# Making a band's 1/std on GpSimd instead of ScalarE and VectorE, in a deformable convolution with a mixture of experts

### What does this kernel compute?

```python
def _ln_t(v, eps=1e-05):
    m = jnp.mean(v, axis=-1, keepdims=True)
    s = jnp.var(v, axis=-1, keepdims=True)
    return (v - m) / jnp.sqrt(s + eps)
...
x = x + _L0_conv_ref(_ln_c(x), w_offset, b_offset, filt)   # bilinear sampling at learned offsets, times a mask
t = _to_tokens(x)
t = t + _L0_ffn_ref(_ln_t(t), gate_w, gate_b, W1, b1, W2, b2)
...
# in _L0_ffn_ref: probs = softmax(xf @ gate_w + gate_b); the two largest are kept as weights
h = jax.nn.gelu(xf @ w1 + bb1, approximate=False)
y = h @ w2 + bb2
acc + we[:, None] * y
```

### What does the change do?

GpSimd adds eps to the band's variance and raises the sum to the power -0.5, two operations on 128 x 1, at the head of each of its steps. ScalarE's square root and VectorE's reciprocal of the band go. ScalarE loads Gelu's table ahead of the flag, where it loaded the square root's, and the table loads between the loop and the first experts go.

```diff
@@ gpsimd, ahead of the work
+            nc.gpsimd.memset(minus_half[:, :], -0.5).then_inc(s.zeroed, 1)
...
+            def inverse_std(b, par):
+                pool.wait_ge(s.mean1_ready, b + 1)
+                nc.gpsimd.tensor_tensor(sd1[:, par:par + 1], mv1[:, par, 1:2], eps_t[:, :], ALU.add).then_inc(s.std1_ready, 1)
+                pool.wait_ge(s.std1_ready, b + 1)
+                nc.gpsimd.tensor_tensor(rs1[:, par:par + 1], sd1[:, par:par + 1], minus_half[:, :], ALU.pow
+                                        ).then_inc(s.rstd1_ready, 1)
@@ gpsimd, step of a band
                     known = isinstance(b, int)
+                    if not known or b >= 1:
+                        inverse_std(b - 1, 1 - par)
                     if not known or b + 4 < BANDS:
                         distances(b + 4, par)
...
                 stamp(BANDS - 1, 3)
+                inverse_std(BANDS - 1, 1)
                 send(0)
@@ scalar
-            def std_band(b, par):
-                act.wait_ge(s.mean1_ready, b + 1)
-                nc.scalar.activation(sd1[:, par:par + 1], mv1[:, par, 1:2], ACT.Sqrt,
-                                     bias=eps_t[:, :]).then_inc(s.std1_ready, 1)
...
-            act.wait_ge(s.warmed, 1)
-            nc.scalar.activation(warm[:, :], ones[:, :], ACT.Sqrt).then_inc(s.warmed, 1)
+            gelu_table(1)
             flag = is_far(act)
...
                     evacuate_samples(b, par, 0)
-                    if not known or b >= 1:
-                        std_band(b - 1, 1 - par)
                     evacuate_samples(b, par, 1)
                     evacuate_samples(b, par, 2)
...
                 evacuate_rows(1)
-                gelu_table(2)
                 gelu(0)
...
                 evacuate_rows(3)
-                std_band(BANDS - 1, 1)
-                gelu_table(3)
                 gelu(2)
...
-                    gelu_table(4)
+                    gelu_table(2)
@@ vector, normalise
-                dve.wait_ge(s.std1_ready, b + 1)
-                nc.vector.reciprocal(rs1[:, par:par + 1], sd1[:, par:par + 1]).then_inc(s.dve_rstd, 1)
-                dve.wait_ge(s.dve_rstd, b + 1)
+                dve.wait_ge(s.rstd1_ready, b + 1)
```

More of the change, by code:

```diff
@@ L107 @@
 N_EARLY = 2
-N_CLEARED = 11
+N_CLEARED = 12
 FIELD_CLEARED = 4
@@ L211, in program @@
         eps_t = sb("eps_t", [P, 1])
+        minus_half = sb("minus_half", [P, 1])
         ones = sb("ones", [P, 1])
@@ L320, in program @@
             "stats8 std8 rstd8 xn_ready xn_stored_first xn_stored_rest xnT_psum xnT_ready conv_psum conv_ready fold_psum "
-            "offs_ready mask_ready near_ready near_psum far_ready dve_stat8 dve_hat dve_stat dve_rstd dve_slow "
+            "offs_ready mask_ready near_ready near_psum far_ready dve_stat8 dve_hat dve_stat dve_slow "
             "pool_step dist_ready hat_ready hi_ready hat3_ready hatT_psum hatT_ready y_psum x_psum y_ready S_ready "
-            "win_0 win_1 win_2 win_3 samp_psum samp_act e_psum x1_ready std1_ready mean1_ready xn2_ready "
+            "win_0 win_1 win_2 win_3 samp_psum samp_act e_psum x1_ready std1_ready rstd1_ready mean1_ready xn2_ready "
             "t_psum xn2T_ready l_psum base_free base_loaded idx_ready gathered gsum_ready g_psum samp_slow "
@@ L659, in gather @@
                                 bass.IndirectOffsetOnAxis(idx[:, c4, k:k + 1], 0)).then_inc(s.gathered, 16)
+                    inverse_std(b, par)
                     at_least(pool, (s.scat_even, s.scat_odd)[par], (b // 2) * 32 if isinstance(b, int) else (b - par) * 16)
@@ L828, in _ @@
                                                  ).then_inc(s.samp_slow, 1)
-                        std_band(b, par)
                         evacuate_tokens(b, par)
@@ L832, in _ @@
                 evacuate_rows(1)
-                gelu_table(2)
-                act.wait_ge(s.warmed, 3)
-                nc.scalar.activation(warm[:, :], ones[:, :], ACT.Copy).then_inc(s.warmed, 1)
                 for i in range(5):
```

### What does the profiler show before the change?

The page is one execution under the profiler, slowest core; times in us unless marked ns, Lnnn a source line. Parts: engine busy times, 40 slices in busy tenths (PEclk is TensorE's granted clock), DMA queues, the critical chain, the costliest instruction groups (busy, mean ns, idle before and its releaser), DMA issues.

```text
span 352.5 us, 10443 instructions
## 1 busy us (share of the span) xinstructions
PE 301.7 (86%) x2603; PEld 266.2 (76%) x2603; DVE 253.2 (72%) x1080; ACT 215.4 (61%) x603; POOL 211.1 (60%) x313
## 2 busy tenths in 40 slices
PE   8999269999999999999999989988669979999400
PEld 6554168888888888888888878887669979999400
DVE  4894527788888888888888897767458654666574
ACT  2234526767676767676767666668386756777742
POOL 5111403367677767676767665647766777777750
PEclk9999759999999999999999999999898998999855
DMA  8956922222222222222222223311337433335945
GB/s 224 260 181 218 407 89 84 76 75 102 92 91 90 100 88 100 84 99 94 83 98 95 92 95 103 99 46 56 82 100 106 135 96 108 88 107 140 379 163 179
DMA packets 33404, 44.11 MB, mean 125 GB/s; under 512 B 5196, under 2 KB 24783, under 8 KB 33232
## 3 DMA queue, kind: packets, MB, share of 16 engines
q1 hardware_dynamic: 27664, 33.91, 31.0%
q0 software_dynamic: 4320, 8.43, 7.1%
q10 hardware_dynamic: 1376, 1.26, 1.1%
HBM read 30.12 MB, written 13.91 MB: 125 GB/s over the span
## 4 chain that ended last, share of the span: by engine, by line
PE 76%; ACT 8%; issue 8%; DVE 4%; POOL 2%; DMA 1%; POOLq 0%; ACTq 0%; DVEq 0%
PE bank L1543 20%; PE bank L1533 18%; PE bank L1603 10%; PE bank L1595 9%; ACT samp L780 6%; PE bank L1447 4%; PE bank L1480 4%; PE bank L1426 2%; PE bank L1587 2%; PE bank L1434 1%; POOL result L636 1%; PE bank L1553 1%; PE bank L1557 1%; DMA y_more<-result 1%; PE bank L1469 1%
## 5 line engine op out<-in xcount | busy, mean ns | idle before, releaser
L636 POOL DMA_INDIRECT result<-y,rows_in x71 | 70.9, 999 | 24.5 <-issue 16.8
L1543 PE MATMUL bank<-filt_sb,samp 128*128 128x128 f32 x576 | 76.6, 281 | 4.5 <-ACT samp L780 3.9
L1533 PE MATMUL bank<-S,xwin 100*128 100x144 f32 x512 | 80.0, 307 | 0.0
L628 POOL DMA_INDIRECT routed<-payload,slot x64 | 63.7, 995 | 22.5 <-issue 15.3
L1543 PEld LDWEIGHTS bank<-filt_sb,samp 128*128 128x128 f32 x576 | 69.6, 192 | 9.4 <-ACT samp L780 8.1
L1533 PEld LDWEIGHTS bank<-S,xwin 100*128 100x128 f32 x512 | 69.4, 194 | 8.2 <-issue 7.3
L752 ACT ACTIVATE ysp<-bank 100x512 f32<-100x512 f32 (+1 forms) x96 | 46.7, 487 | 30.9 <-PE bank L1480 29.9
L972 DVE TENSOR_TENSOR S<-ysp,bank 100x512 f32<-100x512 f32 (+1 forms) x96 | 52.9, 552 | 14.4 <-ACT ysp L752 8.9
L805 ACT ACTIVATE hid<-bank,w_blk 128x128 f32<-128x128 f32 x142 | 44.5, 364 | 29.5 <-PE bank L1595 28.1
L780 ACT ACTIVATE samp<-bank 128x432 f32<-128x432 f32 (+1 forms) x96 | 47.2, 491 | 21.2 <-PE bank L1533 20.1
L1603 PE MATMUL bank<-w_all,hid 128*128 x284 | 49.4, 298 | 3.7 <-ACT hid L805 3.2
(11 more groups left out here) (142 smaller groups left out, 453.7 us busy)
## 6 DMA issues: line engine op xcount, KB each, us to landing
xwin<-lines SPq DMA_DIRECT2D x64, 120.0 KB
xwin<-lines SPq DMA_DIRECT2D x32, 160.0 KB
rows_in<-routed SPq DMA_DIRECT2D x71, 64.5 KB, 2.0
w_all<-in_experts SPq DMA_DIRECT2D x4, 642.0 KB, 10.6
x<-in_x_tiles SPq DMA_DIRECT2D x1, 2048.0 KB, 13.7
wide<-result SPq DMA_DIRECT2D x4, 512.0 KB, 6.7
wide<-in_x_rows SPq DMA_DIRECT2D x3, 512.0 KB, 7.4
lines<-wide SPq DMA_DIRECT2D x3, 512.0 KB, 5.2
```

What stands on the lines that cost most here:

```text
L628: nc.gpsimd.indirect_dma_start(routed, bass.IndirectOffsetOnAxis(slot[:, par, c2:c2 + 1], 0), payload[:, q, c2, :], None).then_inc((s.scat ...
L636: nc.gpsimd.indirect_dma_start(result, bass.IndirectOffsetOnAxis(rows_in[:, slot, C:C + 1].bitcast(U32), 0), y[:, slot, :], None, bounds_c ...
L1533: last = nc.tensor.matmul(bank[5 + (par + g) % 2][:, i * TAPS * TT:(i + 1) * TAPS * TT], xwin[:, q, t, :], weights[:, t], start=True, stop ...
L1543: last = nc.tensor.matmul(bank[7][:, 0:C], samp[:, par, j, :], filt_sb[:, order[j], :], start=(j == 0), stop=(j == TAPS - 1))
```

### How fast was the old version?

| what | value |
|---|---|
| time, median of 3 runs | 354.4 us (353.64 to 354.73) |
| profiled execution: its own time | 354.31 us |
| profiled execution: span | 352.5 us |
| busy share PE, DVE, ACT, POOL | 86%, 72%, 61%, 60% |
| PE busy from 60 to 200 us, granted clock there | 136.29 of 140.00 us, 1.00 |
| chain that ended last: PE, ACT, issue, DVE, POOL | 76%, 8%, 8%, 4%, 2% |
| ACT square roots of bands (L787) | 32, mean 286 ns, 9.2 us in all |
| ACT table loads in all | 8, 1283 ns each |

### Did it help?

The edit cost 2.0% of the run time.

The changed kernel takes 361.19 us (median of 4 runs, 360.81 to 364.08) against 354.29 us for the kernel before (4 runs). The ratio is 1.0197, with a 95% interval of 1.0156 to 1.0238: it is slower, and lies outside the range given. The profiled execution took 360.97 us, its span is 359.2 us.

What follows compares the result with a forecast made beforehand. TensorE, 97% busy, was taken to bound the band loop; 0.2 us, perhaps twice, at the plan and 0.2 us at the loop's end summed to 0.4 to 0.6 us less: 353.9 us, range 353.0 to 356.0 us.

Steps and rivals of the forecast that it cites:

- nothing was to be gained on ScalarE: Band loop: the 286 ns leaving ScalarE per band come off no critical path; the evacuation after the square root awaited TensorE.
- The time of the pair: GpSimd, each band: the two added operations on 128x1 were estimated at 0.5 us together with handovers.
- the pair fits, with about 1 us to spare: GpSimd, each band: variance at 160.91 us, payload from 162.77 us, 1.22 us idle before the split, so the pair fits.
- The way to the other side: A 2 us power operation delays payload and VectorE's product 0.5 us in about 28 bands: about 365 us; slower chance 0.22.
- The gain at the end of the loop: Two table loads disappear; the first was hidden, the second delayed a Gelu for which TensorE idled: 0.2 us less.
- The 0.2 us: Where VectorE also makes the plan, its removed reciprocal shortens the chain of waits by 0.2 us, perhaps twice.

### Why was the prediction wrong?

The main cause, measured: GpSimd's new pair of operations takes 0.84 us per band and stands ahead of the indirect DMA that scatters the rows of an earlier band to their experts. In the band compared the scatter starts 1.74 us behind the variance instead of 0.91, so it lands later. VectorE writes each band's normalised rows, the payload, into one of four buffers used in turn, and the scatter of the band four before still reads the one that comes next. So the payload waits for the landing: 8.6 us in 15 places between 76 and 200 us, against 0.9 us in two places before. VectorE's product for the sampling and its hats (interpolation weights) stand behind the payload in its program and come late with it, and TensorE waits: from 60 to 200 us it was busy 132.22 us, against 136.29 before. With the pair alone added to the kernel before, square root and reciprocal kept, it took 361.93 us, against 361.19 us for the whole change. With eight payload buffers instead of four the changed kernel's bands ran at 64.51 us for eleven, against 67.56 us with four, 64.12 us before the change, and 64.42 us for the kernel before with the same eight buffers.

- That nothing was to be gained on ScalarE was right. The evacuation behind the square root waited 0.16 us for TensorE before and 0.34 us after: what ScalarE was spared became a longer wait.
- The time of the pair was estimated at 0.5 us; it was 0.84 us, of which the power operation alone 0.57. This was too small, but not the step that failed.
- The step that failed is "the pair fits, with about 1 us to spare". It compared the pair with two deadlines: the payload's need of 1/std, and GpSimd's idle time before its split. Both held: in the band compared 1/std was there 1.0 us before the payload began (161.23 to 162.24 us), and GpSimd still idled 0.37 us before its split. The third deadline was left out: the scatter, which stands on GpSimd's queue between the pair and the split, has a landing, and that landing frees a buffer. From the end of the second scatter's issue to the payload that takes the buffer there were 4.20 to 4.97 us before the change in bands 4 to 24; where the payload waited after it, only 3.6 to 4.1 us had passed when it was ready to start, and the landing took 3.95 to 5.25 us. The room shrank from both sides: by the DMA records of the scatters of bands 0 to 20 (those that are complete), the landing came in the median 3.8 us after the second issue's end before the change, and 4.3 us with it; why it takes longer is not shown. The kernel before already ran with little room: its waits, 0.9 us in two places, look like nothing.
- The way to the other side was named as a slow power operation of 2 us that makes the payload late for want of 1/std, and "scatters and splits follow". Slower with later scatters was right, but it took no slow operation and no wait for 1/std: a pair of 0.84 us was enough, because the idle time of an engine is no room for the work that stands in front of that idle time.
- The gain at the end of the loop is not shown. Two table loads were to go there; three went (8 before, 5 after). From band 29 to band 31 the changed kernel's profile is 0.23 us shorter (0.2 us forecast), and a matmul of TensorE that waited 0.20 us behind a table load waits no more. But with eight buffers the same stretch takes 13.76 us with the change and 13.70 us without it, so 0.23 us may be chance. The 0.2 us did not come in the band in which VectorE also makes the plan (counts the experts' blocks): GpSimd's distances now run at the same time as another small operation of VectorE, which took 0.43 us there instead of 0.17, and the band took 6.66 us instead of 6.34.

An issue of these scatters in the profile is short (1007 ns in the mean) and hides what matters here. The Trainium skill, Perfetto Trace Analysis, section "DMA Instruction — SWDGE (GPSIMD)", says that the profiled end of such an instruction is the end of making descriptors, not of the data's movement. The trace agrees: an issue that ended at 79.06 us still held its buffer until 84.31 us.

What stays open: the spans of the two profiles differ by 6.7 us, of which 1.3 us lies ahead of the loop, where profiles of nearly the same code differ by up to 2.1 us. That a small part of the difference in the medians has another cause than the buffer is not excluded. The sum of the payload's waits does not give the loss by itself: with the whole change, with the pair alone, and with GpSimd's distances moved behind the scatter it was 8.6, 7.0 and 4.9 us from 76 to 200 us, while bands 3 to 24 took 127.20, 128.89 and 127.96 us (122.74 before). In the last of these VectorE's hats took 492 ns each instead of 366 beside the moved distances. Eight buffers without a longer loop were not tried, and the kernels with both were slower in all than the kernel before: 359.20 us with the change, 358.2 us without it.

### What carries over to other kernels?

Before work is put on a queue with idle time, look at what stands behind it on that queue, and follow each of those instructions to the last thing that it releases: a DMA's landing frees a buffer, and the time from issue to landing must fit into the ring. Such a ring is a set of buffers used in turn. A wait for a landing that appears in the trace twice for a few tenths can be a ring with little room left, as here, and then costs in most bands as soon as the issue slips. Check it by the gap from the end of the issue to the instruction that reuses the buffer, not by the idle time of the engine.

### What did the runs show of the hardware?

- GpSimd's power operation on 128x1 takes 566 ns, its addition on the same shape 195 ns, and its copy of 128x2 231 ns (means in the changed kernel).
- Two scatters of 128 rows free their buffer late: where VectorE waited for it, it could write 3.95 to 5.25 us after the issue of the second scatter had ended (bands 4 to 24 of the changed kernel).
- Small operations of VectorE that run at the same time as GpSimd's addition on 128x180 take up to 0.53 us instead of 0.17: the 32 operations `chosen` (128x16) took 10.1 us after the change against 5.3 us before, while the copies ahead of them, on which the addition fell before, went from 7.8 to 6.8 us. The Trainium skill, SBUF — State Buffer, section "SBUF: two separate sides", says that these two engines share a pair of ports as an exclusive lock; the longest, 0.53 us, about the length of GpSimd's own operation (502 ns in the mean), agrees with it.
- A hardware loop of eight bands instead of four, with eight bands ahead of it, made the kernel before about 4 us slower (358.2 us against 353.97); at the turn TensorE waited 2.65 us there, and 2.47 us in the changed kernel with the same loop, with nothing in the profile that released it.
